# A fused patch-token, attention and head-FFN kernel on eight cores: VectorE's copies, casts, low parts and masks moved to ScalarE and GpSimd, tails paired, three token groups, every engine's order written anew

## The chip, the cores and the metric

One Trainium2 chip, eight cores, one program on all of them. Each core computes four of the 32 batch rows, and the keys of four shared rows (0 to 3) beside them. The metric is the device time of the slowest core in microseconds; the cores do not talk to each other.

## The reference

```
h  = gelu(unfold(x) @ Wtok + b)            # 4 tokens of 64 features per row, kernel 64x25, step 12
h  = concat([h, txt])                       # 132 positions x 64 features
h  = h + attn(layernorm(h), Wq, Wk, Wv)     # softmax(q k^T) v / 8
h  = h + ffn(layernorm(h), ...)             # of rows 0..3 its heads are taken
# ffn: 4 heads of 16 features, 4 experts each
sx = heads(h);  q, k, v = sx Wq[n,e], sx Wk[n], sx Wv[n]
att  = softmax(q k^T * 4 + causal mask);    o = att v, zero where sx == 0
gate = softmax(o Wgate + b over the experts);  mixed = sum_e gate_e o_e
hn = layernorm16(mixed + residual)
hx = relu(mask(hn W1 + b1)); hx = mask(hx W2 + b2);  f = layernorm16(hx + hn)
out = h + f * softmax over heads (f Wfg)
```

## The kernel before

Every engine has an in-order queue that is written out by hand; semaphores couple them. TensorE is `pe`, VectorE `dve`, ScalarE `act`, GpSimd `pool`, SyncE `sp`.

**Front.** Seven idle matmuls, then the convolution of the image into `banks[7]` (13 taps), a gelu on ScalarE, transposes of the text (`turn_tokens`), scores, softmax and values of the first attention in two groups of four rows (`center1`, `norm1`, `scores`, `exps`, `weigh`, `add_h1`), the second norm, and `heads_of`, which gives `sxT`.

**Split.** `project(b)` makes queries and keys of row b in fp32. They are split into three bf16 parts: `high` (ScalarE), `take_rest` (VectorE), `mid` (ScalarE), `low` (VectorE). SyncE (`send_parts`) and GpSimd (`send_keys`) copy these parts by DMA into `qstack[b]` and `kstack[b]`, six products under each other. SyncE issues 32 such transfers, GpSimd 16.

**Rows.** For each of four rows: `pass1(b, k)` makes scores in three pieces, `row_max` reduces them, `split_max` splits the maxima in three parts (two casts and two subtractions on VectorE), `turn_max` transposes them, `m_out` copies them, `send_maxima` sends them back as three more rows of `qstack` (rows 0 to 2), `pass2(b, n)` makes shifted scores of head n, `exp_main` takes the exponential, `weigh_b` multiplies with the values, `mask_out` (VectorE) multiplies with `nz` on the way out of PSUM, `turn_out` transposes and applies centring and gates. The last four positions of a row are its tail: `tail_scores`, `tail_max` (a mask added, then a maximum), `exp_tail`, `tail_turn`, `tail_weigh`, `mask_tail`, once per row.

**Token part.** Five tiles of positions (four rows and one tile of tails) in four groups, `C_TILES = ((0, 1), (1, 3), (3, 4), (4, 5))`. Steps per group: `c_gates1`, `c_gexp`, `c_mix`, `c_square1`, `c_var1`, `c_deviation1` (a power on GpSimd), `c_norm1`, `c_turn1`, `c_fxT`, `c_first`, `c_hidden`, `c_second`, `c_masked`, `c_center2`, `c_square2`, `c_var2`, `c_deviation2`, `c_head_gates`, `c_affine`, `c_hexp`, `c_result`, `send_out`. A table of times, `C_PLAN`, says at which point of the queues each step stands, and `keep_warm(n, bank)` (L1478) issues n idle matmuls of 128x512, 28 in the table `WARM` and five in `C_WARM`.

ScalarE needs the table of gelu once and then that of exp. Before the change two one-element activations load them early: `warm` at L762 (gelu) and L769 (exp).

Of the kernel before, what the change touches and what calls it, by code (L numbers as in the profile page):

```python
# [13 lines left out]
BF16 = mybir.dt.bfloat16  # L14
# [38 lines left out]
LAST = 2 * TAIL  # L53
# [25 lines left out]
C_BANKS = (5, 6, 0, 1)  # L79
# [3 lines left out]
C_PLAN = {  # L83
    "gates": (11.97, 15.997, 17.467, 20.05),
    "gexp": (12.03, 16, 18, 20.68),
    "mix": (12.033, 17.147, 18.03, 20.9),
    "square1": (13.967, 17, 20.053, 20.97),
    "var1": (13.997, 17.497, 20.65, 21.0),
    "deviation1": (16.997, 18.13, 20.653, 24.09),
    "norm1": (17.437, 18.1, 20.967, 26.197),  # L90
    "turn1": (17.53, 19.1, 21.22, 26.05),
    "fxT": (17.44, 19.073, 24.123, 26.82),
    "nonzero": (18.003, 21, 24.08, 26.83),
    "first": (18.997, 20.047, 24.12, 26.85),
    "hidden": (18.06, 21.05, 24.097, 27.05),
    "second": (19, 21.3, 26.227, 27.127),
    "masked": (20.62, 21.5, 26.227, 27.153),
    "center2": (20.9, 24.15, 26.23, 28.203),
    "square2": (21, 26.197, 26.93, 28.24),
    "var2": (24.083, 26.41, 26.9, 28.063),  # L100
    "deviation2": (24.156, 26.936, 27.01, 28.7),
    "head_gates": (26.2, 27.69, 28.063, 30),
    "affine": (26.197, 27.157, 28.2, 28.703),
    "hexp": (26.9, 28.237, 28.3, 28.73),
    "result": (26.847, 28.267, 28.8, 30.03),
    "send": (26.257, 26.87, 27.72, 28.27)}
# [20 lines left out]
NA = _columns(CA, ("ident", P), ("same", TG), ("wv2", P), ("hl_even", P), ("hl_odd", P))  # L127
# [1932 lines left out]
```

## Time and profile before

| | us |
|---|---|
| runs (three) | 108.56, 113.02, 108.44 |
| median | 108.56 |
| profiled execution, span of its slowest core (core 6) | 106.1 |
| spans of the other cores in it | 100.3 to 106.0 |
| busy on core 6: TensorE / VectorE / ScalarE / GpSimd | 88.4 / 64.1 / 39.4 / 33.0 |

No time is listed for the profiled execution alone: the table sets its span beside the median of the runs, which is 2.46 us more. A busy time counts an instruction from start to end, so a busy TensorE may run at either of its clocks.

### The profile page before, as it was taken

To read this page: it belongs to the slowest core of one execution; us is meant where nothing else is said; L and a number is where in the kernel's file an instruction comes from. 1 tells how busy PE (TensorE), PEld (TensorE's weight loads), DVE (VectorE), ACT (ScalarE), POOL (GpSimd) and SP (SyncE) were. 2 spreads that over 40 slices of the span, in tenths; PEclk is the share of its full clock that TensorE was granted. 3 is DMA by queue.
4 is the path that set the end of the run, shared out by engine and by line. 5 is a ranking of instruction groups with operands and counts; after the bars stand their busy time and mean duration, and the time that the engine had idled before them with its cause. 6 is when DMAs were issued, how large, how long until landed. Compare 5 with 4: busy or idle time off the path is not lost.

```text
span 106.1 us, 1721 instructions; the slowest of 8 cores (100.3 to 106.1 us)
## 1 busy us (share of the span) xinstructions
PE 88.4 (83%) x563; PEld 52.2 (49%) x567; DVE 64.1 (60%) x232; ACT 39.4 (37%) x115; POOL 33.0 (31%) x66
## 2 busy tenths in 40 slices
PE   5999789999889996964599999999997749997600
PEld 2582565767636674732423526736425424374400
DVE  5836734604650474499874565479679999236572
ACT  0526223600143547601244638535846241121310
POOL 7103510000060538995002500200030504367660
PEclk9999999999999999999655599999999996555555
DMA  2978000000000134443333100000000000000001
GB/s 49 273 164 310 2 0 0 0 6 0 0 3 0 26 89 117 107 103 83 88 83 87 49 8 0 8 0 0 6 0 0 0 3 0 0 0 12 0 12 26
DMA packets 7034, 4.55 MB, mean 43 GB/s; under 512 B 2220, under 2 KB 6761, under 8 KB 7026
## 3 DMA queue, kind: packets, MB, share of 16 engines
q1 hardware_dynamic: 5842, 3.52, 12.9%
q10 hardware_dynamic: 576, 0.62, 2.2%
q0 software_dynamic: 608, 0.31, 1.3%
q8 instruction: 4, 0.07, 0.3%
q14 instruction: 4, 0.03, 0.1%
HBM read 2.11 MB, written 0.14 MB: 21 GB/s over the span
## 4 chain that ended last, share of the span: by engine, by line
PE 58%; DVE 20%; ACT 9%; issue 5%; POOL 2%; DMA 2%; DVEq 0%; POOLq 0%
PE bank L1478 9%; PE bank L1732 4%; PE bank L1738 3%; PE bank L1761 3%; PE bank L1488 3%; PE bank L1835 3%; PE bank L1775 2%; DMA qstack<-mpartsT 2%; DVE mx L1200 2%; PE bank L1844 2%; ACT probs L701 2%; PE bank L1505 2%; PE bank L1543 2%; PE bank L1520 2%; PE bank L1709 2%
## 5 line engine op out<-in xcount | busy, mean ns | idle before, releaser
L595 POOL TENSOR_TENSOR rs<-var,half_neg 128x4 f32<-128x4 f32 (+1 forms) x8 | 9.3, 1171 | 22.0 <-DVE var L1301 18.9
L1478 PE MATMUL bank<-idle 128*128 128x512 bf16 x29 | 12.4, 557 | 2.1 <-DVE idle L973 1.2
L834 ACT ACTIVATE pT<-bank 128x512 f32<-128x512 f32 x16 | 9.2, 590 | 8.4 <-PE bank L1738 8.4
L627 POOL DMA_DIRECT2D kstack<-parts x16 | 8.3, 529 | 4.7 <-ACT parts L793 4.6
L1200 DVE TENSOR_REDUCE mx<-bank 128x4 f32<-128x512 f32 (+1 forms) x12 | 8.0, 684 | 2.8 <-PE bank L1713 2.8
L595 POOL TENSOR_TENSOR rstd<-var,half_neg 128x4 f32<-128x4 f32 x4 | 4.0, 1010 | 16.0 <-DVE var L1029 10.0
L1709 PE MATMUL bank<-kstack,qstack 96*128 96x64 bf16 (+1 forms) x64 | 5.6, 229 | 2.3 <-DVE mx L1200 1.6
L1732 PE MATMUL bank<-masks_sb 128*128 128x512 bf16 x16 | 7.1, 445 | 0.2 <-DMA qstack<-mpartsT 0.2
L1738 PE MATMUL bank<-qstack,kstack 99*128 99x512 bf16 (+1 forms) x16 | 7.1, 446 | 0.0
L1478 PEld LDWEIGHTS bank<-idle 128*128 128x128 bf16 x33 | 3.6, 127 | 5.8 <-issue 4.2
L649 POOL DMA_DIRECT2D qstack<-mpartsT x3 | 1.8, 613 | 14.8 <-ACT mpartsT L827 14.8
L1709 PEld LDWEIGHTS bank<-kstack,qstack 96*128 96x128 bf16 x64 | 4.0, 110 | 4.6 <-issue 2.9
L1188 DVE TENSOR_TENSOR rest<-bank,parts 128x396 f32<-128x396 f32 x4 | 2.3, 568 | 5.5 <-ACT parts L793 5.5
L1761 PE MATMUL bank<-pT,va 128*32 128x512 f32 x32 | 4.6, 645 | 0.6 <-issue 0.6
L1775 PE MATMUL bank<-k,u_sb 128*128 128x84 f32 x32 | 4.5, 283 | 0.0
L1775 PEld LDWEIGHTS bank<-k,u_sb 128*128 128x128 f32 x32 | 4.2, 197 | 0.6 <-DVE u_sb L1220 0.6
L1713 PE MATMUL bank<-masks_sb 128*128 128x256 bf16 (+1 forms) x12 | 4.4, 365 | 0.0
L1844 PE MATMUL bank<-w,fxT 64*128 64x80 f32 x10 | 3.4, 442 | 0.8 <-DVE zT L1327 0.8
L1835 PE MATMUL bank<-hT,fc_sb 65*64 65x128 f32 (+1 forms) x8 | 2.9, 463 | 1.1 <-DVE hT L1321 1.1
L1220 DVE TENSOR_TENSOR u_sb<-bank,nz 128x512 f32<-128x512 f32 x4 | 2.7, 686 | 1.7 <-PE bank L1761 1.7
L1193 DVE TENSOR_TENSOR parts<-rest,parts 128x396 bf16<-128x396 f32 x4 | 2.3, 571 | 2.4 <-ACT parts L798 2.4
L1844 PEld LDWEIGHTS bank<-w,fxT 64*128 64x128 f32 x10 | 2.5, 302 | 2.5 <-DVE zT L1327 2.0
(245 smaller groups left out, 199.5 us busy)
## 6 DMA issues: line engine op xcount, KB each, us to landing
qstack<-parts SPq DMA_DIRECT2D x24, 66.0 KB, 2.6
k<-in_c SPq DMA_DIRECT2D x1, 522.5 KB
masks_f<-in_masks SPq DMA_DIRECT2D x1, 264.0 KB, 3.6
kstack<-parts POOLq DMA_DIRECT2D x16, 16.5 KB, 2.4
text<-in_txt ACTq DMA_DIRECT2D x2, 128.0 KB, 4.3
tokw_sb<-in_tokw ACTq DMA_DIRECT2D x1, 224.0 KB, 3.3
tokw_sb<-in_tokw SPq DMA_DIRECT2D x1, 192.0 KB, 4.2
kA<-in_ca SPq DMA_DIRECT2D x1, 136.0 KB, 5.6
```

Of the source, the lines that this page charges most:

```text
L595: return pool.tensor_tensor(rs, var, half_neg[0:rows, 0:n], ALU.pow)
L627: pool.dma_start(kstack[b][in_stack(i)], parts[b][0:P:2, part, QH:PCOLS]).then_inc(keys_in[b], 16)
L834: act.activation(pT[b % 2][:, n, :], banks[2 + n % 2][:, :], ACT.Exp).then_inc(s_ex, 1)
L1200: dve.tensor_reduce(dst, banks[k % 2][:, :].rearrange("p (a t) -> p a t", t=keys), axis=AX, op=ALU.max).then_inc(s_p1_free, 1)
L1478: pe.matmul(bank[:, :], idle[:, 0:P], idle[:], start=True, stop=True)
L1709: pe.matmul(bank[:, i * keys:(i + 1) * keys], qstack[b][0:ROWS, n, cols], kstack[b][0:ROWS, n, 0:keys], start=(i == 0), stop=False)
L1732: pe.matmul(bank[:, :], ident_bf, mask_cols, start=True, stop=False)
L1738: pe.matmul(bank[:, :].rearrange("p (h q) -> p h q", h=NE // 2), kstack[b][0:rows, n, 0:MAIN], by_half(b, n, rows), start=False, stop=True ...
L1761: mm = pe.matmul(banks[4][HP * n:HP * (n + 1), :], va[:, b, n, :], pT[b % 2][:, n, :], start=True, stop=True)
L1775: mm = pe.matmul(bank[0:rows, e * OC:(e + 1) * OC], src, c("wo")[:, e * OC:(e + 1) * OC], start=True, stop=True)
L1835: pe.matmul(c_bank(g)[0:D, 0:n], fc_sb[:, D:2 * D], hT[:, g, 0:n], start=True, stop=True).then_inc(s_fc2, 1)
L1844: pe.matmul(dst, fxT[0:D, g, cols], w2[:], start=True, stop=False)
```

## The change

What it does, by place:

- **To ScalarE**: `widen_gmat`, `tok_keys`, `tok_scaled`, `tok_queries`, `tok_values`, `residual_weights`, `ffn_tables`, `residuals`, both casts of the maxima (`max_high`, `max_mid`), and a plain copy of the weighed row out of PSUM (`row_out`).
- **To GpSimd**: `cast_masks`, `scale_wq`, `center_weights`, `value_blocks`, `low` of rows 1 to 3, `norm1`, `norm2` and `add_text` of group 1, `tail_residuals`, the mask of rows 0 to 2 in place (`mask_row`), `c_norm1` and `c_nonzero` of groups 0 and 1.
- **Tails in pairs**: two rows' tails are one problem; the mask comes in by one more matmul, so `tail_max` is one reduction. Two rounds instead of four.
- **Three token groups**, `C_TILES = ((0, 2), (2, 4), (4, 5))`; the last tile is read straight from PSUM (`tile_of`) with no `tile_out`.
- **The last row in halves**: `exp_half`, `weigh_half`, `mask_half`.
- **The convolution** gives tokens down the partitions (14 taps with the bias as one, 64 columns moving instead of 32), so that the gelu writes them as their norm reads them and the transpose between the two goes; `tokens_down` regroups a copy beside that path.
- **Orders**: every queue is one written list. `load_gelu` is no longer called first, and `load_exp` no longer ahead of the first exponential. 57 idle matmuls instead of 33.

```diff
-C_TILES = ((0, 1), (1, 3), (3, 4), (4, 5))
+C_TILES = ((0, 2), (2, 4), (4, 5))
-C_BANKS = (5, 6, 0, 1)
+C_BANKS = (5, 6, 1)
...
+            def low(b):
+                pool.wait_ge(s_mid, b + 1)
+                pool.tensor_tensor(parts[b][:, 2, :], rest[b][:], parts[b][:, 1, :], ALU.subtract).then_inc(s_low[b], 1)
+            def mask_row(b):
+                pool.wait_ge(s_uev, b + 1)
+                pool.wait_ge(s_nz, 1)
+                u = u_sb[b % 2][:].rearrange("p (h t o) -> p h t o", h=NE // 2, o=2)
+                pool.tensor_tensor(u, u, nz[:, ROW_ORDER[b], 0:MAIN].unsqueeze(1).unsqueeze(3).broadcast_to([P, NE // 2, MAIN, 2]),
+                                   ALU.mult).then_inc(s_uc, 1)
...
+            def max_high(b):
+                act.wait_ge(s_p1_free, P1 * (b + 1))
+                act.activation(mparts[b][:, 0, :], mx[b][:], ACT.Copy).then_inc(s_mhigh, 1)
+            def max_mid(b):
+                act.wait_ge(s_mrest, b + 1)
+                act.activation(mparts[b][:, 1, :], mrest[b][:], ACT.Copy).then_inc(s_mmid, 1)
+            def row_out(b):
+                act.wait_ge(s_av, b + 1)
+                if b > 1:
+                    act.wait_ge(s_tT, b - 1)
+                act.activation(u_sb[b % 2][:], banks[4][:, :], ACT.Copy).then_inc(s_uev, 1)
...
-            act.wait_ge(s_warm, 1)
-            act.activation(warm[:, 1:2], warm[:, 0:1], ACT.Gelu)
-            square1(0)
...
+            square1(0)
+            widen_gmat()
+            tok_gelu()
+            turned(0)
...
-                dve.tensor_tensor(st_m[:], banks[7][:, 0:S], c("tmask"), ALU.add).then_inc(s_stm, 1)
-                dve.wait_ge(s_stm, b + 1)
-                dve.tensor_reduce(nmt[:], st_m[:], axis=AX, op=ALU.max, negate=True).then_inc(s_nmtd, 1)
+                dve.tensor_reduce(nmt[:], banks[7][:, 0:S], axis=AX, op=ALU.max, negate=True).then_inc(s_nmtd, 1)
...
+            def tile_of(tile):
+                if tile == ROW_TILES[B - 1]:
+                    return banks[4][:, 0:NE * OC].rearrange("p (e f) -> p e f", e=NE)
+                return o_tiles[:, tile]
...
+            def weigh_half(h):
+                b = B - 1
+                if h:
+                    pe.wait_ge(s_p1_free, P1 * B)
+                else:
+                    pe.wait_ge(s_oc, b)
+                cols = slice(h * (QCOLS // 2), (h + 1) * (QCOLS // 2))
+                for n in range(NH):
+                    pe.wait_ge(s_ex, NH * b + n + 1 + (h if n == NH - 1 else 0))
+                    mm = pe.matmul(row_bank(b, h)[HP * n:HP * (n + 1), cols], va[:, b, n, :], pT[b % 2][:, n, cols], start=True, stop=True)
+                mm.then_inc(s_av, 1)
```

ScalarE at the start of the program, before: the gelu (`tokT`) has its table from the second row on, and the table of exp comes right behind the tokens.

```order
L762 ACT_TABLE_LOAD
L762 ACTIVATE warm<-warm 128x1
L677 ACTIVATE sq<-xc 128x4x64
L766 ACTIVATE tokT<-bank,k 64x32
L768 ACTIVATE tok<-bank 16x128
L769 ACT_TABLE_LOAD
L769 ACTIVATE warm<-warm 128x1
```

ScalarE at the same place, now; `gmat` is `widen_gmat`, which waits for TensorE.

```order
L783 ACT_TABLE_LOAD
L783 ACTIVATE sq<-xc 128x4x64
L887 ACTIVATE gmat<-bank 64x64 x2
L874 ACT_TABLE_LOAD
L874 ACTIVATE tok<-bank 32x64
L788 ACTIVATE xnT<-bank 128x2x128
L894 ACTIVATE xnT<-bank 64x4x4 x2
L793 ACTIVATE zt<-bank 128x256
L799 ACTIVATE v_all<-bank 128x4x64
L783 ACTIVATE sq<-xc 128x4x64
L898 ACTIVATE k_xnT<-bank 64x32
L807 ACT_TABLE_LOAD
```

The load for gelu stands directly ahead of the gelu, and that of exp ahead of the first exponential. Two more loads stand later in this queue, one by `load_gelu` (L870) and one ahead of `exp_main(0, 0)` (L993): five instead of two.

GpSimd from the keys of row 0 to the first maxima, before (`parts` to `kstack` is `send_keys`, `nz` the mask of non-zero heads, `qstack` is `send_maxima`).

```order
L627 DMA kstack<-parts 16x4x132 x4
L590 COPY probs<-probs 128x16
L627 DMA kstack<-parts 16x4x132 x12
L658 TENSOR_SCALAR nz<-sxT 128x528
L649 DMA qstack<-mpartsT 3x8x256 x2
```

The same stretch, now; `masks_sb` is `cast_masks`, `parts` is `low` of rows 1 and 2.

```order
L694 DMA kstack<-parts 16x4x132 x4
L619 CAST masks_sb<-masks_f 128x532
L654 TENSOR_TENSOR parts<-rest,parts 128x396
L694 DMA kstack<-parts 16x4x132 x2
L593 COPY probs<-probs 128x16
L694 DMA kstack<-parts 16x4x132 x2
L654 TENSOR_TENSOR parts<-rest,parts 128x396
L694 DMA kstack<-parts 16x4x132 x3
L683 TENSOR_SCALAR nz<-sxT 128x528
L694 DMA kstack<-parts 16x4x132
L716 DMA qstack<-mpartsT 3x8x256
```

A cast and two subtractions now stand between the keys of row 0 and the first `send_maxima`; the keys of row 3 have moved behind `send_maxima(1)`.

TensorE's end, before: the second layers (L1835) and the centring (L1844, L1845) of the last three groups.

```order
L1835 MATMUL bank<-hT,fc_sb 64x256
L1828 MATMUL bank<-fxT,fc_sb 64x128
L1844 MATMUL bank<-w,fxT 128x80
L1845 MATMUL bank<-w,zT 128x80
L1844 MATMUL bank<-w,fxT 128x80
L1845 MATMUL bank<-w,zT 128x80
L1819 MATMUL bank<-kA,yn 64x128
L1835 MATMUL bank<-hT,fc_sb 64x128
```

TensorE's end, now (L1966 is `c_second`, L1974 and L1975 `c_center2`, L1951 `c_turn1`, L1593 idle matmuls).

```order
L1966 MATMUL bank<-hT,fc_sb 64x256
L1593 MATMUL bank<-idle 128x512 x2
L1974 MATMUL bank<-w,fxT 128x80
L1975 MATMUL bank<-w,zT 128x80
L1974 MATMUL bank<-w,fxT 128x80
L1975 MATMUL bank<-w,zT 128x80
L1951 MATMUL bank<-kA,yn 64x128
L1593 MATMUL bank<-idle 128x512 x2
L1960 MATMUL bank<-fxT,fc_sb 64x128
L1593 MATMUL bank<-idle 128x512 x2
L1966 MATMUL bank<-hT,fc_sb 64x128
L1593 MATMUL bank<-idle 128x512 x2
```

One group of 128 columns less stands there, and six pairs of idle matmuls stand between the steps behind the last `turn_out`.

## Rows read from the trace of the kernel before

**Rows 1.** The page: busy times, the granted clock in 40 slices, the chain by engine.

```profile
PE 88.4 (83%) x563; PEld 52.2 (49%) x567; DVE 64.1 (60%) x232; ACT 39.4 (37%) x115; POOL 33.0 (31%) x66
PEclk9999999999999999999655599999999996555555
...
PE 58%; DVE 20%; ACT 9%; issue 5%; POOL 2%; DMA 2%; DVEq 0%; POOLq 0%
```

**Rows 2.** Timeline, ScalarE, front: start, us, engine, line, operation, idle before and releaser.

```profile
8.33 0.27 ACT L768 ACTIVATE tok<-bank 16x128 f32<-16x128 f32 x1 [0.68 <-PE bank L1596]
8.62 1.28 ACT L769 ACT_TABLE_LOAD   x1
9.91 0.20 ACT L769 ACTIVATE warm<-warm 128x1 f32<-128x1 f32 x1
```

**Rows 3.** Timeline, front: the norm on VectorE and TensorE, the first projection.

```profile
10.12 0.42 DVE L1000 TENSOR_TENSOR xn<-xc,rstd 128x256 f32<-128x256 f32 x1 [0.72 <-POOL rstd L595]
...
33.94 0.69 PE L1662 MATMUL bank<-sxT,k 128*128 128x132 f32 x4
```

**Rows 4.** Timeline, SyncE's queue: its first and last of 32 stack transfers.

```profile
35.42 0.67 SPq L540 DMA_DIRECT2D qstack<-parts  x1
...
55.07 1.88 SPq L540 DMA_DIRECT2D qstack<-parts  x3
```

**Rows 5.** Timeline, VectorE: the split of the maxima, rows 0 and 1.

```profile
47.12 0.51 DVE L1206 CAST mparts<-mx 128x16 bf16<-128x16 f32 x1
47.66 0.17 DVE L1208 TENSOR_TENSOR mrest<-mx,mparts 128x16 f32<-128x16 f32 x1
47.87 0.60 DVE L1210 CAST mparts<-mrest 128x16 bf16<-128x16 f32 x1
...
52.52 0.17 DVE L1206 CAST mparts<-mx 128x16 bf16<-128x16 f32 x1
```

**Rows 6.** Timeline, GpSimd, the same stretch.

```profile
40.35 6.04 POOL L627 DMA_DIRECT2D kstack<-parts  x12
46.42 2.02 POOL L658 TENSOR_SCALAR nz<-sxT 128x528 f32<-128x528 f32 x1
```

**Rows 7.** Groups by form: GpSimd and VectorE.

```profile
L595 POOL TENSOR_TENSOR rs<-var,half_neg 128x8 f32<-128x8 f32 x2 | 3.3, 1638 | 6.7 <-DVE var L1301 5.6 <-DVE var L1333 1.2
L633 POOL TENSOR_TENSOR fo_g<-fo,k 128x64 f32<-128x64 f32 x3 | 0.9, 297 | 1.3 <-DVE hg L1350 0.8 <-DVE fo L1347 0.4
L633 POOL TENSOR_TENSOR fo_g<-fo,k 128x128 f32<-128x128 f32 x1 | 0.4, 411 | 0.7 <-DVE fo L1347 0.7
...
L1220 DVE TENSOR_TENSOR u_sb<-bank,nz 128x512 f32<-128x512 f32 x4 | 2.7, 686 | 1.7 <-PE bank L1761 1.7
```

**Rows 8.** Timeline, TensorE: first and second passes of the rows, last turn.

```profile
49.01 0.41 PE L1709 MATMUL bank<-kstack,qstack 96*128 96x64 bf16 x8
...
53.17 0.61 PE L1732 MATMUL bank<-masks_sb 128*128 128x512 bf16 x1
...
69.47 0.39 PE L1732 MATMUL bank<-masks_sb 128*128 128x512 bf16 x1 [0.18 <-DMA qstack<-mpartsT]
...
83.98 1.17 PE L1775 MATMUL bank<-k,u_sb 128*128 128x84 f32 x8
```

**Rows 9.** Timeline, the last tile's steps behind it, and the last step.

```profile
93.07 0.20 DVE L1307 TENSOR_TENSOR yn<-y,rs 128x64 f32<-128x64 f32 x1
...
99.20 0.71 PE L1844 MATMUL bank<-w,fxT 64*128 64x80 f32 x2 [0.38 <-DVE zT L1327]
...
103.94 0.28 DVE L1371 SCALAR_TENSOR_TENSOR res<-fo_h,hinv,h1c 128x64 f32<-128x64 f32 x1
```

**Rows 10.** Windows: stretch, busy us of PE, PEld, DVE, ACT, POOL; granted clock, DMA.

```profile
50.00:55.00 5.00, 3.52 (x28) 1.59 (x29) 4.35 (x16) 1.42 (x4) 0.37 (x1) 0.60 0.36 89
55.00:60.00 5.00, 4.80 (x30) 2.30 (x30) 2.01 (x7) 3.36 (x11) 2.15 (x3) 0.50 0.33 85
85.00:90.00 5.00, 3.43 (x15) 1.77 (x16) 4.64 (x21) 1.65 (x6) 1.02 (x2) 0.86 0.01 2
```

More of the change, by code:

```diff
@@ L158 @@
 V8 = Marks("sum inv r res")
-M4 = Marks("high rest mid low")
 class Names:
@@ new lines, in _ @@
+            exp_main(0, 0)
+            m_out(1)
+            exp_tail(0)
+            exp_main(0, 1)
+            exp_main(0, 2)
+            tok_xn2_turned(1)
+            tail_probs(0)
+            tail_queries(2)
+            square2(1)
+            exp_main(0, 3)
+            exp_main(1, 0)
+            max_high(2)
+            row_out(0)
+            max_mid(2)
+            exp_main(1, 1)
+            m_out(2)
+            exp_main(1, 2)
+            tail_queries(3)
+            tile_out(0)
@@ new lines, in _ @@
+            exp_main(1, 3)
+            row_out(1)
+            exp_main(2, 0)
+            exp_tail(1)
+            exp_main(2, 1)
+            max_high(3)
+            exp_main(2, 2)
+            max_mid(3)
+            tile_out(1)
+            exp_main(2, 3)
+            tail_probs(1)
+            turned2(1)
+            c_gexp(0)
+            row_out(2)
+            residuals()
+            m_out(3)
+            tile_out(2)
+            c_square1(0)
+            tile_out(3)
+            exp_main(3, 0)
@@ L1458, in _ @@
-            split(0)
+            center1(0)
+            variance1(0)
+            tok_center()
+            tok_variance()
+            norm1(0)
+            tok_norm()
+            center1(1)
+            maxima(0)
+            variance1(1)
+            tok_max(0)
+            tok_blocks(0)
+            attended(0)
+            add_text(0)
+            center2(0)
+            tok_h1(0)
+            variance2(0)
+            tok_center2(0)
+            tok_variance2(0)
+            norm2(0)
+            tok_norm2(0)
@@ new lines, in _ @@
+            tokens_down()
+            keep_warm(3, banks[6])
+            turn_tokens(0)
+            keep_warm(1, banks[6])
+            turn_keys()
+            make_z(0)
+            make_v(0)
+            scores(0)
+            keep_warm(1, banks[6])
+            tok_values()
+            tok_queries()
+            keep_warm(5, banks[6])
+            turn(0)
+            turn4(0)
+            tok_scores(0)
+            keep_warm(1, banks[3])
+            weigh(0)
+            tok_turn(0)
+            turn_tokens(1)
@@ new lines, in _ @@
+            pass1(2, 1)
+            pass1(2, 2)
+            pass2(1, 0)
+            weigh_b(0)
+            tail_weigh(0)
+            pass2(1, 1)
+            pass2(1, 2)
+            turn_max(2)
+            turn_out(0)
+            pass2(1, 3)
+            pass1(3, 0)
+            pass1(3, 1)
+            weigh_b(1)
+            tail_scores(1)
+            pass2(2, 0)
+            pass1(3, 2)
+            pass2(2, 1)
+            pass2(2, 2)
+            turn_out(1)
+            pass2(2, 3)
@@ new lines, in _ @@
+            tail_turn(1)
+            turn2(1)
+            turn_max(3)
+            weigh_b(2)
+            tail_weigh(1)
+            residuals()
+            turn_out(2)
+            turn_out(3)
+            pass2(3, 0)
+            pass2(3, 1)
+            pass2(3, 2)
+            c_turn1(0)
+            pass2(3, 3)
+            c_first(0)
+            weigh_half(0)
+            weigh_half(1)
+            turn_out(4)
+            c_second(0)
+            keep_warm(2, banks[7])
+            c_turn1(1)
@@ L1988, in laid_out @@
             wq[r, j, 2 * n + half::2 * NH] = h["L0_ffn_wq"][n, e].T
-            for t in range(LAST):
-                tmask[HP * n + half * 2 * LAST + 2 * t + j, S - LAST + t + 1:] = BIG
             wo[r, e, k] = center
```

1299 lines of the change are left out of this document (650 added, 649 removed).

## Prediction

> **What bounds the kernel now.** I read the page's head and its chain first. The span is 106.1 us; the chain that ended last is 58% TensorE, 20% VectorE and 9% ScalarE, while TensorE is busy for 83% [rows 1]. So TensorE's order and clock set most of the time, with VectorE in the gaps. The timelines then give five milestones: `project(0)` at 33.94 [rows 3]; the first `pass2` at 53.17 and the last `turn_out` from 83.98 to 85.15 [rows 8]; the last step ends at 104.22 [rows 9], and 1.9 us of output transfer follow. The windows give the clock: 0.60 in 50 to 55, 0.50 in 55 to 60, 0.86 in 85 to 90 [rows 10], and the 40 slices show about 53 to 61 at 1.2 GHz, 61 to 88 at 2.4 GHz, and the rest at 1.2 GHz again [rows 1]. The first 50 us read 9, but I take durations from their own rows, whatever the slice says. I work out each milestone for the changed order, all against the span of 106.1; the median of the runs lies 2.46 above it, and I carry that over.
>
> **Front, to `project(0)`: 33.9 becomes 34.2.** `load_gelu` is not called first, so the table of gelu is loaded (1.28 us [rows 2]) behind `widen_gmat`, with TensorE waiting for the tokens. The convolution ends 0.45 later than before (64 columns move instead of 32, two taps' worth of records more, about 0.12 us each), ScalarE's copies of `gmat` end at 8.75, the load at 10.05, the gelu at 10.3. On VectorE `tok_center` and `tok_variance` stand ahead of `norm1(0)` and wait for that gelu: the norm starts at 11.3 instead of 10.12 [rows 3]. One transpose and a copy of the tokens are gone, which gives part of that back: the first exponentials start at 17.8, where they did. Their own load (1.28) is behind `tok_scaled` at 16.5 and ends with the maxima. The first `weigh` then starts at 22.3, within 0.2 of before; `turn_tokens(1)`, `make_v(1)` and `make_z(1)` (some 2 us) have moved behind it, beside the second norm, where idle matmuls stood. Net +0.3, between -0.7 (idle matmuls short, norm ready) and +1.5 (both loads exposed).
>
> **Split and maxima, to the first `pass2`: 53.2 becomes 52.1.** Row 0's maxima come 1.3 us sooner, since `take_rest(3)` and `low(3)` no longer stand ahead of them on VectorE. Each of the two casts of row 0 took 0.51 and 0.60 on VectorE beside `nz`, but 0.17 in row 1 [rows 5, 6]; on ScalarE I count 0.2 and a handover of 0.06 each way, so a split costs about 0.9 in either place except that one, which saves 0.8. But row 1's stack still comes through SyncE: 32 issues from 35.42 to 56.95 [rows 4], 0.62 each, and row 1 now begins with its low part, which GpSimd makes behind row 0's keys, `cast_masks` and its wait for `mid(1)`. GpSimd's subtraction of 396 columns: 297 ns for 64 and 411 for 128 [rows 7] give 1.78 ns a column, so 0.89 us. SyncE stands idle from 40.5 to 41.9; row 1's stack lands at 49.1, and `pass1(1, 0)` starts there as before (49.01 [rows 8]). Then come the row's maxima. `send_maxima(0)` leaves GpSimd at 49.4 and lands near 51.8. So the split's gain is swallowed, and `pass2(0, 0)` gains 1.1. The fourth and fifth table load lie here: `load_gelu` near 43, covered by the wait for stack 0, and that of exp ahead of `exp_main(0, 0)`, where it delays the first exponential from 52.3 to 53.6; before, that one came at 54.24, so the queue is still ahead.
>
> **Rows, to the last `turn_out`: 85.1 becomes 81.5.** Two tail rounds are gone (their scores, mask, maximum, exponential, turn and weighing: about 2.5 us of TensorE and VectorE slots), and the wait for the maxima of row 2, which ended at 69.47 [rows 8], goes since `max_high` to `send_maxima(2)` are done some 6 us before `pass2(2, 0)` is. New on ScalarE are three `row_out` (0.59 each) and, behind each, `mask_row` on GpSimd: 512 columns at 1.78 ns make 1.1 us in place of VectorE's 0.69 [rows 7]. So weighing to `turn_out` takes 1.0 longer per row; TensorE has `pass2` and `pass1` in that gap for rows 0 and 1, and the tail's weighing and `residuals` for row 2. By hand along the four queues, with the short TensorE durations, `weigh_b(1)` comes at 63, `weigh_b(2)` at 68.7, `pass2(3, 0)` at 73.1; then `c_gexp(1)` waits for VectorE's gates until 75.5 with three exponentials behind it, the halves are weighed by 79.0, and `turn_out(4)` ends at 80.6. I add 0.9 for the stretch at 1.2 GHz, which before covered 8 us here.
>
> **Token part: 19.1 us from the last turn to the last step become 16.0.** Before, the last tile's norm waited until 93.07 behind groups 1 and 2, and its centring until 99.20 [rows 9]. Now the last tile is read from PSUM (0.45 of `tile_out` gone), there is one group less, and two norms and two `nonzero` run on GpSimd. In the new order, with the clock at 2.4 GHz, I get from 80.6: gates 81.7, y 83.9, norm 85.8, centring done 89.9, the last power 92.3, last step 94.1, which is 13.5 us. At 1.2 GHz throughout it is 19.5: each `c_second` of 256 columns costs 1.05 instead of 0.5, each pair of idle matmuls 0.86, and they now stand ahead of work that is ready. GpSimd has three powers of 1.64 or 1.02 per layer in a row [rows 7]. The clock fell at 88.9 before; falling there again leaves about half of the part slow, so 16.0.
>
> **The sum.** 106.1 - 3.6 (up to the last turn: +0.3 front, -1.4 split, -2.5 rows) - 3.1 (token part) = 99.4 of span, and 99.4 + 2.46 = **101.9 us**, 6% less than 108.56.
>
> **Where the Trainium skill speaks against it.** ScalarE's row shows a load of 1.28 us, with the tokens' copy ended at 8.60 and the next activation at 9.91, so nothing but the load lies between them [rows 2]; three more loads are 3.85 us, of which I put 2.4 on the path. The Trainium skill ("ScalarE: Activation LUTs", "What ACT_TABLE_LOAD costs") adds a drain of 1.38 us to each switch; by that the three would be 8 us, and the time about 2.8 us more, if the two exposed ones paid it. The trace does not show a drain, so the sum goes by the row.
>
> Beside GpSimd's `nz` VectorE's cast took 0.51 us and the subtraction with two inputs from SBUF between the two casts 0.17, as elsewhere [rows 5, 6]. The Trainium skill ("GPSIMD Engine Reference", "8. Key points") says that instructions with two SBUF inputs contend as well; by that each of VectorE's steps beside a `mask_row` would be longer, and the time by perhaps 1 us. The row does not bear it out, so it stays in the range.
>
> **The rivals.**
>
> *The clock stays up in the token part* (2.4 GHz to the end). For it: twelve idle matmuls stand there, six times two, instead of five. Against: the clock fell at 88.9 with 3.4 of 5 us busy [rows 10], and the waits for GpSimd's powers stay. The token part takes 13.5 to 14.5: 99.4 + 2.46 - 2 = 99.9, down to 98.5.
>
> *GpSimd becomes the bound.* Its `nz` costs 3.8 ns a column (2.02 us for 528 [rows 6]), twice what I took. At that price a low part is 1.5, the cast 2.0, a masked row 1.95. Between row 0's keys and `send_maxima(0)` that adds 2.3 us, all of it ahead of row 1's keys and of the maxima, and 0.85 for each of three masked rows, of which two hold up `turn_out`: +4.0 to +4.5, a time of 106. For it: twelve transfers already took 6.04 us there [rows 6]. Against: `fo_g` has the same form as the moved steps (two inputs, one result), `nz` has two comparisons.
>
> *Slower than before: the clock does not come back at 61.* Before, it was at 1.2 GHz from 53 to 61 and came back after TensorE had been busy for 4.80 of 5 us [rows 10]. Now TensorE waits near 49 for row 1's stack, near 51.8 for the maxima and near 53.6 for the table. If these holes keep it low until the rows are over, the 61 to 79 stretch, three quarters TensorE, takes about 9 us more: 111. It decides at about half of that stretch, from which on the gain of 6.7 is gone.
>
> *The change does not do what it says*: fillers in waits would be fillers ahead of ready work at four places (20.0, 31.8, 84.5, 88), worth 0.3 to 0.9 each, 1 to 2 us in sum; these are inside the range.
>
> **How the numbers follow.** The forecast, 100 to 104.5, has 0.58; the clock up at the end, 98.3 to 100, has 0.17; GpSimd as bound, 104.5 to 107, has 0.15; the clock staying down, above 108, has 0.06; what none of these foresees has 0.04. The range of 98.5 to 106.5 holds a little over 0.85. A measurement of this kernel can tell about 2% from no change, which is 106.4 and 110.7: faster 0.84, same 0.10, slower 0.06.
>
> **What would show it.** In the changed profile: five table loads, the second ending near 10 with the gelu right behind it, the fifth directly ahead of the first `pT`; the norm near 11.3; SyncE idle between row 0 and row 1; `low` on GpSimd at 0.9 and `mask_row` at 1.1; `pass2(0, 0)` near 52, the last `turn_out` near 81.5, the last step near 97.5. The forecast is wrong if GpSimd's steps cost double, if row 1's stack lands much after 49, or if the granted clock's low stretches are longer than 8 us in the middle.

## The result, and the profile after

| | before | after |
|---|---|---|
| median of five runs, us | 108.56 (107.86 to 113.02) | 94.98 (94.78 to 95.61) |
| span of the profiled execution's slowest core | 106.1 | 92.9 (core 2) |
| busy: TensorE / VectorE / ScalarE / GpSimd | 88.4 / 64.1 / 39.4 / 33.0 | 77.9 / 51.0 / 45.1 / 46.8 |

The ratio is 0.880, 95% interval 0.874 to 0.886, taken from undisturbed runs alone; in the profiled execution of after, one die's cores are some 1.9 us longer than the other's, which is far less than the difference. The forecast of 101.9, with 98.5 to 106.5, missed by 7 us. The run time of the profiled execution is 94.78, 1.9 over its span.

The page of after, as in [rows 1]: busy times, granted clock in 40 slices, chain by engine.

```profile
PE 77.9 (84%) x591; PEld 45.3 (49%) x596; DVE 51.0 (55%) x161; ACT 45.1 (49%) x133; POOL 46.8 (50%) x87
PEclk9999999999999999998556999999999999999955
PE 31%; POOL 21%; issue 17%; DVE 13%; ACT 7%; SPq 6%; DMA 3%; POOLq 0%; DVEq 0%
```

`PE` is TensorE, `DVE` VectorE, `ACT` ScalarE, `POOL` GpSimd. TensorE is as busy as before by share, but holds 31% of the chain instead of 58%. The slow stretch in the middle has three slices instead of four, and at the end only two are left of ten.

Timeline of after, core 2, the front: TensorE's idle matmuls and first projection, ScalarE's first two table loads and what follows each.

```profile
8.83 1.25 PE L1593 MATMUL bank<-idle 128*128 128x512 bf16 x5
9.41 1.28 ACT L874 ACT_TABLE_LOAD   x1
10.71 0.21 ACT L874 ACTIVATE tok<-bank 32x64 f32<-32x64 f32 x1
15.16 1.28 ACT L807 ACT_TABLE_LOAD   x1
16.45 1.16 ACT L807 ACTIVATE probs<-bank,nmax 128x132 f32<-128x132 f32 x4
28.70 0.69 PE L1767 MATMUL bank<-sxT,k 128*128 128x132 f32 x4 [0.17 <-ACT sxT L863]
```

Five idle matmuls take 1.25 us at 8.83. Before, five of them took 2.31 on core 6, and that core's long durations went on to 31 us. On seven of after's eight cores the five take 1.25 us, on core 3 2.19. So the changed kernel has TensorE at 2.4 GHz some 20 us earlier than that core, and `project(0)` starts at 28.70 instead of 33.94 [rows 3], although on this core the convolution waited 1.58 us for its weights.

The middle, TensorE's row 1 and row 0's first shifted score (L1838), and the last table load.

```profile
44.57 0.61 PE L1815 MATMUL bank<-kstack,qstack 96*128 96x64 bf16 x8 [1.68 <-DMA qstack<-parts]
47.95 0.63 PE L1838 MATMUL bank<-masks_sb 128*128 128x512 bf16 x1
49.19 1.28 ACT L993 ACT_TABLE_LOAD   x1
50.49 0.60 ACT L993 ACTIVATE pT<-bank 128x512 f32<-128x512 f32 x1
```

TensorE waits 1.68 us for row 1's stack; the matmul behind it is at 1.2 GHz. The windows, with the columns of [rows 10], show where the clock was low.

```profile
40.00:45.00 5.00, 3.16 (x30) 2.21 (x30) 2.97 (x11) 2.42 (x12) 4.56 (x7) 0.85 0.34 77
45.00:50.00 5.00, 5.00 (x31) 2.17 (x28) 2.81 (x8) 1.24 (x3) 1.94 (x3) 0.50 0.34 83
80.00:85.00 5.00, 4.83 (x25) 2.12 (x24) 2.77 (x10) 1.22 (x4) 4.08 (x4) 1.00 0.01 3
85.00:90.00 5.00, 1.85 (x10) 0.82 (x8) 4.37 (x25) 1.25 (x6) 3.86 (x8) 0.79 0.07 15
```

At the end the clock stays at 1.00 until 85, and TensorE has hardly any work left behind that. Last turn and last step, to be read beside [rows 8] and [rows 9]:

```profile
76.17 1.23 PE L1897 MATMUL bank<-k,u_sb 128*128 128x84 f32 x8
90.68 0.28 DVE L1494 SCALAR_TENSOR_TENSOR res<-fo_h,hinv,h1c 128x64 f32<-128x64 f32 x1
```

The same span, cut at the four milestones (profiled cores, us):

| segment | before | forecast | after |
|---|---|---|---|
| to `project(0)` | 33.9 | 34.2 | 28.7 |
| to `pass2(0, 0)` | 19.2 | 17.9 | 19.25 |
| to the end of the last turn | 32.0 | 29.4 | 29.45 |
| to the end of the last step | 19.1 | 16.0 | 13.6 |

Against the forecast the front is 5.5 us short, the token part 2.4, and the second segment 1.35 long: 6.5 us of span. The median lies 2.08 us above the span, where the forecast carried over 2.46.

### The profile page after: what moved, and what is told of

Same layout as the page of the kernel before. It is cut to its first block, busy times and chain, and to the rows that moved or that the text cites. A ratio compares the mean times of both kernels' runs of the same rounds, so it can differ in the third digit from the quotient of the medians.

```text
span 92.9 us, 1760 instructions; the slowest of 8 cores (89.8 to 92.9 us)
## 1 busy us (share of the span) xinstructions
PE 77.9 (84%) x591; PEld 45.3 (49%) x596; DVE 51.0 (55%) x161; ACT 45.1 (49%) x133; POOL 46.8 (50%) x87
## 4 chain that ended last, share of the span: by engine, by line
PE 31%; POOL 21%; issue 17%; DVE 13%; ACT 7%; SPq 6%; DMA 3%; POOLq 0%; DVEq 0%
POOL rs L599 6%; SPq L527 4%; PE bank L1593 3%; PE bank L1815 3%; PE bank L1838 3%; PE bank L1844 3%; DMA qstack<-parts 3%; PE bank L1897 2%; POOL kstack L694 2%; SPq L529 2%; POOL rstd L599 2%; PE bank L1867 2%; DVE om L1412 2%; PE bank L1819 2%; PE bank L1767 1%
## 5 line engine op out<-in xcount | busy, mean ns | idle before, releaser
L1593 PE MATMUL bank<-idle 128*128 128x512 bf16 x52 | 17.0, 430 | 1.8 <-DVE idle L1162 1.2
L599 POOL TENSOR_TENSOR rs<-var,half_neg 128x8 f32<-128x8 f32 (+1 forms) x6 | 8.6, 1435 | 4.9 <-DVE var L1424 4.2
L993 ACT ACTIVATE pT<-bank 128x512 f32<-128x512 f32 x15 | 8.7, 590 | 1.4 <-PE bank L1844 1.3
L1593 PEld LDWEIGHTS bank<-idle 128*128 128x128 bf16 x57 | 5.0, 107 | 6.8 <-issue 3.1
L1844 PE MATMUL bank<-qstack,kstack 99*128 99x512 bf16 (+1 forms) x16 | 6.6, 414 | 0.0
L1838 PE MATMUL bank<-masks_sb 128*128 128x512 bf16 x16 | 6.6, 410 | 0.0
L664 POOL TENSOR_TENSOR u_sb<-u_sb,nz 128x512 f32<-128x512 f32 x3 | 3.5, 1154 | 4.8 <-ACT u_sb L946 4.8
L1257 DVE TENSOR_REDUCE k_max<-bank 16x1 f32<-16x132 f32 x2 | 0.6, 282 | 7.2 <-PE bank L1692 7.2
L1608 PE MATMUL bank<-tokw_sb,xs 128*32 128x64 f32 x26 | 2.6, 271 | 1.6 <-DMA tokw_sb<-in_tokw 1.6
L599 POOL TENSOR_TENSOR k_rs<-k_var,half_neg 16x1 f32<-16x1 f32 (+1 forms) x3 | 1.8, 593 | 4.1 <-DVE k_var L1282 2.8
L1608 PEld LDWEIGHTS bank<-tokw_sb,xs 128*32 128x32 f32 x26 | 2.2, 143 | 2.7 <-DMA tokw_sb<-in_tokw 1.8
L678 POOL TENSOR_SCALAR fx_nz<-fxT 64x256 f32<-64x256 f32 x2 | 2.2, 1096 | 2.4 <-ACT fxT L1034 2.4
L1867 PE MATMUL bank<-pT,va 128*32 128x512 f32 x24 | 3.3, 605 | 0.0
```

What stands on the lines that cost most here:

```text
L599: return pool.tensor_tensor(rs, var, half_neg[0:rows, 0:n], ALU.pow)
L993: act.activation(pT[b % 2][:, n, :], banks[2 + n % 2][:, :], ACT.Exp).then_inc(s_ex, 1)
L1593: pe.matmul(bank[:, :], idle[:, 0:P], idle[:], start=True, stop=True)
L1608: mm = pe.matmul(banks[7][0:TK, 0:D], patch, tokw_sb[:, i, :], start=(i == 0), stop=(i == TAPS - 1))
L1838: pe.matmul(bank[:, :], ident_bf, mask_cols, start=True, stop=False)
L1844: pe.matmul(bank[:, :].rearrange("p (h q) -> p h q", h=NE // 2), kstack[b][0:rows, n, 0:MAIN], by_half(b, n, rows), start=False, stop=True ...
```

## The experiments

**Which part brings the clock up: the convolution's form, each way.** On the changed kernel:

```diff
-mm = pe.matmul(banks[7][0:TK, 0:D], patch, tokw_sb[:, i, :], ...)
+mm = pe.matmul(banks[7][0:D, 0:TK], tokw_sb[:, i, :], patch, ...)
```

> The changed kernel with the convolution's two operands swapped back: the weights stand still and 32 columns of image move, 28 times, as in the kernel before; the gelu reads a 32x32 piece twice, so the image tokens are wrong from there on. Theory 1 (the convolution with 64 columns moving is what brings TensorE to 2.4 GHz near 8 us): the idle matmuls behind it take 2.3 us for five instead of 1.25, the first projection starts near 33 instead of 28.7 on the slowest cores, and the time is 98.5 to 100 against 95.0. Theory 2 (the orders, the moved steps and the new idle matmuls behind the convolution bring the clock up): 94.5 to 95.5, at most 0.5 more. Theory 3 (the data's landing sets it, the convolution waited 1.6 us in the middle): no change either, and five idle matmuls in 1.25.

> The kernel before with only the convolution's operands swapped: the image stands still and 64 columns of weights move, 26 times; ScalarE's gelu becomes two of 32 partitions (0.3 us more), and the image tokens are wrong. Theory 1 (the form of the convolution raises the clock): the clock is up from about 9 us on all cores, the first projection starts near 29 instead of 28.7 to 35.1, and the time is 103.5 to 105 instead of 108.6. Theory 2 (orders and new idle matmuls do it): 108.3 to 109, with cores that differ in when the clock rises as before.

e1: 96.17 (94.62 to 96.31). The five idle matmuls take 1.87 to 2.32 us on seven cores, 1.25 on the eighth, but every core is at 2.4 GHz by 16 us, and the first projections start between 27.8 and 30.3. So the form of the convolution does raise the clock by 8 us, and is worth only about 1 us, as the idle matmuls behind it do the same some four us later. e2: 108.08 (105.38 to 112.60) against 110.94 (107.13 to 111.54) for the kernel before, measured beside it. Core 4 of e2, TensorE: five idle matmuls, then `make_z` (128x256) for group 0 and again for group 1.

```profile
7.94 1.25 PE L1479 MATMUL bank<-idle 128*128 128x512 bf16 x5
11.17 0.67 PE L1506 MATMUL bank<-xnT,gmat 128*128 128x256 f32 x2 [0.57 <-ACT xnT L682]
19.16 1.06 PE L1506 MATMUL bank<-xnT,gmat 128*128 128x256 f32 x2
```

The clock came up and was lost again at about 13. Seven of e2's eight cores have it up at 8 or 9, three (0, 2 and 3) still have it at 18, and `project(0)` starts between 28.4 and 32.8, where before's cores start between 28.7 and 35.1. In the kernel before, the swap alone is worth 2.9 us by the medians and 1.8 by the lowest runs, both inside the spread of its runs. Theory 1 holds for the raising, theory 2 for the keeping; the time is theory 2's.

**The idle matmuls.** Four kernels without some or all of them, and two of the kernel before, one with more, one with none; the seven ahead of the convolution stay everywhere, so "none" means these seven. The middle of the changed kernel has 13 (the expectation of e16 says 14):

```diff
-            keep_warm(5, banks[5])
-            keep_warm(3, banks[6])
...
-WARM = {'inputs': 7, 'text_keys': 5, 'token_norm': 0, 'token_queries': 2, 'probs': 0, ...
+WARM = {'inputs': 7, 'text_keys': 5, 'token_norm': 1, 'token_queries': 2, 'probs': 4, ...
```

> The changed kernel without its idle matmuls, but for the seven ahead of the convolution; nothing of the result is left out. Theory A (the idle matmuls hold the clock in the front and in the token part): the clock falls in the front and behind the last turn, and the time is 100 to 104. Theory B (the real work alone holds it, the idle matmuls stand in waits and cost nothing): 94.5 to 95.5. Theory C (they stand in front of ready work): 93 to 94.

> The changed kernel without the 25 idle matmuls between the convolution and the first projection; the seven ahead of it and the 25 behind it stay. Theory 1 (they hold the clock that the convolution brought up): the clock falls near 12, the first projection starts at 31.5 to 33 as without any idle matmul, and comes back behind it; the time is 98 to 100. Theory 2 (the front's gain is held by any part of them): 95 to 96.

> The changed kernel without the 14 idle matmuls between the first projection and the last turn; those of the front and of the end stay. Theory 1 (the holes at the maxima and at row 1's stack lose the clock on every core): 1.2 GHz from about 42 to 55 on all cores, 96.5 to 99. Theory 2 (it is lost there anyway, on some cores, with or without them): 95 to 96.5.

> The changed kernel without the twelve idle matmuls behind the last turn. Theory 1 (they hold the clock in the token part): it falls there to 1.2 GHz, the part takes 16 to 19.5 us instead of 13.6, and the time is 97.5 to 100. Theory 2 (the token part waits for VectorE and GpSimd, TensorE's clock counts little): 94.5 to 96.

> The kernel before with 58 idle matmuls instead of 33, put into its own waits (front 8 more, row 0's maxima and row 1's stack 10 more, token part 7 more); nothing else is changed. Theory 1 (the idle matmuls, by the clock, are most of what the change gained): every core has the clock up by about 13 us and most keep it past 45; the first projection starts at 29 to 30 on all cores, and the time is 99 to 103. Theory 2 (idle matmuls hold the clock only with the new convolution and the shorter orders): 105 to 108, with cores that differ by several us as before. Theory 3 (they stand in front of ready work at 1.2 GHz, 0.43 each): 109 to 112.

> The kernel before without its idle matmuls, but for the seven ahead of the convolution: the fourth corner beside the two kernels and the changed one without them (106.0). Theory 1 (the orders and moved steps alone are worth some 6 us at either clock, the idle matmuls the rest): 111 to 114. Theory 2 (the 33 idle matmuls of the kernel before gave it nothing): 110 to 111.5. Theory 3 (they cost it time): under 109.

| median, us | no idle matmuls | its own | 58 |
|---|---|---|---|
| order of before | 109.34 (108.25, 110.44) | 108.56 (33 of them) | 102.49 (100.46 to 104.34) |
| changed order | 106.02 (105.38 to 106.42) | 94.98 (57 of them) | |

Without the 25 of the front the changed kernel takes 105.08 (103.93 to 105.42), without the 13 of the middle 97.47 (96.36, 98.58), without the twelve at the end 97.56 in one run and 103.16 in the other, in which a core fell in the rows as described below. In the changed order the idle matmuls are worth 11.0 us; without those of the front alone 10.1 are lost, so the parts do not add up: the clock of a later stretch hangs on what came ahead of it. In the old order 58 of them are worth 6.9 (8.7 against the kernel before measured beside e5), and its 33 gave nothing that can be measured. All else in the change is worth 3.3 us where there are none (5.8 if e3 and e12 are each set against the kernel before measured beside them, 110.94 and 108.51), and 7.5 between e5 and after. By the lowest run of each kernel the four differences are 10.6, 7.8, 2.9 and 5.7. So the larger part of the gain is idle matmuls, and the rest pays more where they hold the clock. Theory 1 holds for e5 and e16, theory A for e3, theory 2 for e12, the last two with times a little outside what was said. For e7 theory 1 has the fall right and the price too low: `project(0)` starts at 31.8 to 34.2 and the clock comes back only between 36 and 50, which makes 105 where 98 to 100 was said. For e8 it holds for the fall and for the time of 97.56; the token part takes 14.6 to 16.4 where 16 to 19.5 was said.

No run takes apart what else changed: the tails in pairs, the three token groups, the halves of the last row, and the steps of the front and of the norms that moved. The segments say where it can lie. On the three cores of e5 whose granted clock is 1.00 from 35 to 86 (0, 2 and 6), `project(0)` to `pass2(0, 0)` takes 18.6 to 18.9 and on to the end of the last turn 29.4 to 29.7. In after, the five cores whose clock is up there (1, 4 to 7) take 17.4 to 18.0 and 29.2 to 29.5. Core 6 of e5, the first matmul of `pass2(0, 0)` and the last turn, and then core 6 of after:

```profile
49.21 0.39 PE L1733 MATMUL bank<-masks_sb 128*128 128x512 bf16 x1
77.55 1.06 PE L1776 MATMUL bank<-k,u_sb 128*128 128x84 f32 x8
45.09 0.39 PE L1838 MATMUL bank<-masks_sb 128*128 128x512 bf16 x1 [0.21 <-DMA qstack<-mpartsT]
73.06 1.23 PE L1897 MATMUL bank<-k,u_sb 128*128 128x84 f32 x8
```

That is 29.4 against 29.2: with the clock up, the rows of the old order take as long as those of the new one. The token part takes 16.2 to 17.3 in e5 and 13.6 in after; how much of that is its new order, and how much the clock, which on these three cores of e5 is at 0.50 from 88 on, no run separates.

e3, core 2: a stretch of the front, with the columns above.

```profile
20.00:25.00 5.00, 5.00 (x24) 3.46 (x23) 1.96 (x7) 0.60 (x3) 0.69 (x3) 0.50 0.01 3
```

and e7, the same stretch on core 7 and then on core 3, and eight products of the first `weigh` on either:

```profile
20.00:25.00 5.00, 5.00 (x19) 3.24 (x17) 0.45 (x2) 1.39 (x5) 2.25 (x5) 1.00 0.01 3
20.00:25.00 5.00, 5.00 (x19) 3.19 (x18) 1.12 (x5) 1.33 (x5) 1.60 (x4) 0.50 0.02 3
23.11 1.97 PE L1670 MATMUL bank<-v_all,probsT 128*128 128x65 f32 x8
22.25 1.97 PE L1670 MATMUL bank<-v_all,probsT 128*128 128x65 f32 x8
```

The column reads 1.00 on core 7 and 0.50 on core 3, but the same eight products take 1.97 us on both, against 1.11 in after (at 19.93, core 2). So both are at 1.2 GHz, and the 1.00 of core 7 is not the clock of these products; it is the same reading as that of before's core 6. Core 3 later, at 2.4 GHz by its durations too (a shifted score's 512 columns take 0.38 there):

```profile
70.00:75.00 5.00, 5.00 (x47) 2.88 (x42) 2.80 (x8) 4.07 (x12) 1.73 (x2) 1.00 0.00 0
```

TensorE is busy for 5.00 of 5.00 here as there, at either clock. A full busy column says nothing of the clock, and the granted clock in the front is to be believed only where durations agree with it.

e8 prices the token part. On core 0, at 1.2 GHz from about 79 on:

```profile
75.64 1.23 PE L1897 MATMUL bank<-k,u_sb 128*128 128x84 f32 x8
92.97 0.28 DVE L1494 SCALAR_TENSOR_TENSOR res<-fo_h,hinv,h1c 128x64 f32<-128x64 f32 x1
```

That is 17.3 from turn to last step against 14.5 in after: on this core the twelve are worth 2.8 us. On all cores of e8 but core 5, which had fallen before, the clock falls to 0.50 between 78 and 82. From the end of the last turn to that of the last step e8's cores take 14.6 to 16.4 us and after's all 13.6, so the twelve are worth 1.1 to 2.8.

**Table loads.** `load_gelu` first, `load_exp` right behind `tok_gelu`, both gone from the middle:

```diff
+            load_gelu()
             square1(0)
             widen_gmat()
             tok_gelu()
+            load_exp()
```

> The changed kernel with the table of gelu loaded first, that of exp right behind the gelu, and no load in the middle: two loads instead of five, all else in place. Theory 1 (a load costs its 1.28 us wherever its engine is waited for, and two of the three extra ones are waited for): the gelu starts at 9.4 instead of 10.7, the first exponentials 1.3 to 1.8 us sooner, the exponential of row 0 another 1.6 us sooner where the maxima allow it: 92 to 93.5 against 95.0. Theory 2 (the waits behind the loads take the room: row 1's stack and the maxima set the first shifted scores): only the front's 1.3 is left or nothing, 94 to 95.

In the execution in which no core lost its clock: 92.09, with spans of 87.7 to 90.2 instead of 89.8 to 92.9. The slowest core gains 2.7 us by three loads fewer and the fastest 2.1, so 0.7 to 0.9 each. But three of its four runs took 101.8 to 102.2, with one or two cores at 98.5 to 100.3 and the rest at 87 to 90. Core 4, ScalarE:

```profile
8.65 0.21 ACT L874 ACTIVATE tok<-bank 32x64 f32<-32x64 f32 x1
8.89 1.28 ACT L877 ACT_TABLE_LOAD   x1
13.53 1.16 ACT L807 ACTIVATE probs<-bank,nmax 128x132 f32<-128x132 f32 x4 [0.45 <-DVE nmax L1194]
```

The load of exp is hidden behind the tokens' copy, and the exponentials wait for the maxima, no longer for a table.

**The moved steps, put back.** `mask_out` of rows 0 to 2 on VectorE in place of `row_out` and `mask_row`; and `low(1)` to `low(3)`, `max_high` and `max_mid` on VectorE.

```diff
-            row_out(0)
-            mask_row(0)
             max_rest(2)
+            mask_out(0)
             max_low(2)
```

> The changed kernel with the masks of rows 0 to 2 back on VectorE, read from PSUM as before, instead of a copy on ScalarE (0.60) and a multiplication on GpSimd (1.15). Theory 1 (TensorE has other work in that gap, the move costs and gains nothing): cores whose clock stays up have the same spans as in the changed kernel, within 0.5, time 94.5 to 95.8. Theory 2 (weighing to turn is on the path, and VectorE's steps beside the masks are stretched): 1 to 2 us less, 93 to 94. Theory 3 (VectorE is the scarcer engine here, as the change assumes): 0.5 to 1.5 more, 95.5 to 96.5.

> The changed kernel with the low parts of rows 1 to 3 and both casts of the maxima back on VectorE. Theory 1 (the split's gain is swallowed by the stack of row 1, as forecast): the first shifted scores of row 0 start within 0.5 us of the changed kernel's 47.95 on a core with the same clock, time 94.5 to 96. Theory 2 (the moves are what shortened the middle): 0.5 to 0.6 more for each of six steps of VectorE before row 0's maxima are sent, 1.5 to 3 us later, 96.5 to 98.

e10: 94.17 and 94.54 where no core fell, 102.5 and 102.9 where one or two did. e11: 102.5 to 103.8, with at least one fallen core in every run; the other cores end at 89.1 to 93.7, as in after. In after the second matmul of `pass2(0, 0)` comes 17.6 behind `project(0)` on core 6, whose clock is up; in e11 17.0 behind on core 4 and 17.3 on core 2, and TensorE waits 0.2 to 0.5 us for row 1's stack instead of 1.0 to 1.7. So these moves to GpSimd and ScalarE gain nothing in either place. They cost VectorE something: its steps with two inputs from SBUF, beside GpSimd's `mask_row`, in after:

```profile
56.44 1.16 POOL L664 TENSOR_TENSOR u_sb<-u_sb,nz 128x512 f32<-128x512 f32 x1 [2.13 <-ACT u_sb L946]
56.49 1.13 DVE L1318 TENSOR_TENSOR mparts<-mrest,mparts 128x16 bf16<-128x16 f32 x1 [0.64 <-ACT mparts L940]
67.32 1.15 POOL L664 TENSOR_TENSOR u_sb<-u_sb,nz 128x512 f32<-128x512 f32 x1 [1.00 <-ACT u_sb L946]
67.49 1.94 DVE L1412 TENSOR_TENSOR om<-o_tiles,g 128x256 f32<-128x256 f32 x2
```

The same two in e10, where GpSimd has no mask:

```profile
57.16 0.17 DVE L1312 TENSOR_TENSOR mparts<-mrest,mparts 128x16 bf16<-128x16 f32 x1
68.12 1.07 DVE L1416 TENSOR_TENSOR om<-o_tiles,g 128x256 f32<-128x256 f32 x2
```

0.17 against 1.13 and 1.07 against 1.94.

Theory 1 holds for e10. For e11 theory 1 holds on the cores that did not fall; the time is that of the fallen ones, which neither theory had.

**The core that falls.** e8 and e11 were profiled with such a core. Core 0 of e11, and core 2 beside it: the turn of the tails (`turn_out(3)`, 16 positions).

```profile
67.75 1.27 PE L1905 MATMUL bank<-k,u_tail 128*16 128x84 f32 x8
66.72 0.76 PE L1905 MATMUL bank<-k,u_tail 128*16 128x84 f32 x8
```

On core 0 the granted clock in two stretches:

```profile
66.00:68.00 2.00, 2.00 (x19) 1.65 (x19) 1.97 (x3) 0.77 (x4) 0.59 (x1) 0.95 0.00 0
68.00:70.00 2.00, 2.00 (x13) 1.13 (x10) 1.06 (x4) 1.06 (x3) 0.85 (x1) 0.50 0.00 0
```

TensorE was busy for 2.00 of 2.00 on both sides. Ahead of the fall stood 3.4 us of small products (32 of the tails' weighing with 16 columns, the residuals with 32, the turn of the third row with 84). It is the same place on core 6 of e11 and core 5 of e8, and there the clock stays at 0.50 to the end, 30 us later: 99.7 to 101.5. Four kernels went after this, and three were run again.

```diff
-            keep_warm(2, banks[5])      # ahead of pass1(1, 0)
+            keep_warm(8, banks[5])      # e6; six in e9, e13, e14
...
+            keep_warm(2, banks[6])      # e9, ahead of tail_weigh(1) and again of residuals()
...
+                keep_warm({2: 2, 3: 3}.get(i, 0), bank)   # e13, e17: in turn_out
...
+            pass2(3, 0)                 # e14
             residuals()
             turn_out(2)
+            pass2(3, 1)                 # e14
             turn_out(3)
```

> The changed kernel with two table loads, and eight idle matmuls instead of two ahead of row 1's first pass, where TensorE waits 1.3 to 1.8 us for the stack. Theory 1 (that hole is where a core loses its clock, and with it up to 10 us): all cores at a mean granted clock of 0.95 or more, spans 87.5 to 90 on every core of every run, time 91 to 92.5, no run near 102. Theory 2 (the clock falls elsewhere, or by chance of the chip): again runs of 101 to 102 with one or two cores near 100.

> The changed kernel with two table loads, six idle matmuls instead of two ahead of row 1's first pass, and four new ones around the weighing of the second pair of tails, the place where in the kernel without idle matmuls at the end one core of eight fell to 1.2 GHz and stayed there. Theory 1 (the runs of 102 are one core that loses its clock in that stretch of small products, and four idle matmuls, 0.86 us, prevent it): every core's span 88.5 to 91 in every run, time 92 to 93.5, no run near 102. Theory 2 (it falls elsewhere, or the four are too few): again some runs of 101 to 103 with one core near 100.

> The changed kernel with two table loads, six idle matmuls instead of two ahead of row 1's first pass, two idle matmuls just ahead of the turn of the third row and three ahead of the turn of the tails (1.1 us in all). Theory 1 (the clock falls because the products from the tails' weighing to the tails' turn are small ones): no core falls near 68, every span 88.5 to 91.5, time 92.5 to 94. Theory 2 (it falls whatever stands there): one core near 100 in about half of the runs, as with four idle matmuls further ahead.

> The same with no idle matmuls in that stretch, but the first two shifted scores of the last row (512 columns each) moved in between: one ahead of the residuals, one ahead of the turn of the tails; ScalarE's copy of the last row's maxima moves ahead of that of the residuals. Theory 1: no core falls there, spans 87.5 to 90.5, time 91.5 to 93. Theory 2: one core near 100 in about half of the runs.

> The changed kernel once more, on the same chip as the two before. Theory 1 (it is as exposed as its variants and had luck five times): some runs of 102 to 105 with one core near 100 to 102. Theory 2 (its own timing keeps the clock in that stretch): all runs 94.5 to 96.

> The version with two table loads, the hole at row 1's stack filled and five idle matmuls inside the two turns, once more. If these prevent the fall: no core at 97 or more in any run, time 91 to 94. If the four runs were luck: a core near 100 in two or more of six runs.

> The changed kernel with two table loads alone, once more, beside it. If that version is exposed: a core near 100 in half of the runs or more, 101 to 103, the others at 91.5 to 93. If the first time was chance: no such run, 92 to 93.

| kernel | median, us | runs | with a core at 97 or more |
|---|---|---|---|
| changed kernel (and e15) | 94.98, 95.28 | 11 | 0 |
| two loads (e4 and e18) | 101.83, 101.48 | 10 | 7 |
| + hole filled (e6) | 102.61 | 4 | 3 |
| + four idle ahead (e9) | 97.90 | 6 | 3 |
| + five idle in the turns (e13 and e17) | 93.48, 93.68 | 10 | 0 |
| two shifted scores between (e14) | 103.26 | 4 | 4 |

The filled hole does its part: the granted clock of e6 is 1.00 from 15 to 80 us on all eight cores of its profile, where three cores of after dip between 40 and 50. It does not prevent the fall. Five idle matmuls inside the two turns do, on the evidence of ten runs of ten, against three of ten without (e4, e18) and four of ten with the hole filled but none inside the turns (e6, e9). The medians of that version are 93.5 and 93.7, beside 95.3 for the changed kernel measured with the first of them, a difference under 2% that also holds the three loads fewer; it is the fastest that holds in every run. e14 refutes the plain form of theory 1, that small products by themselves are what does it: with the twelve matmuls of two shifted scores (128 or 512 columns) moved in between, all eight cores of its profile fall, between 65 and 72. There TensorE had also gained a wait (0.28 us for ScalarE's copy of the maxima). Why the changed kernel, with the same products in the same order, fell in none of eleven runs is open; it arrives there with another distance from the middle's holes, and no run separates that.

## Why the prediction was wrong

**Front: the failed step.** "The first `weigh` then starts at 22.3, within 0.2 of before", net +0.3, came out at 19.30 and -5.2. The table loads and the norm (11.83 against 11.3) fell near the forecast; the exponentials were already 1.35 early (16.45 against 17.8). But every TensorE duration came from core 6 of before, which ran at 1.2 GHz until 31 us, while the page's clock row read 9 there. I wrote that I take durations from their own rows, and did, and then carried them over as if they were the instructions' own. They belonged to a clock: `make_z` 1.19 and 0.70, five idle matmuls 2.31 and 1.25, the first `weigh` 3.1 and 1.7. The other cores of before showed it: `project(0)` started at 28.68 on core 4, which had its clock up at 11.8, and at 35.08 on core 2. After's eight cores start it at 27.7 to 29.0, about where before's best core does. The spans of before go with it: 100.3, 101.6 and 102.7 on the three cores that start at 28.7 to 30.1, 104.2 to 106.1 on the five that start at 31.6 to 35.1. e3 and e7 confirm it: idle matmuls of the front out, 105 to 106.

**Split: right in mechanism, missed in size by a clock that fell.** `send_maxima(0)` left 15.0 us behind `project(0)` against 15.2 forecast, SyncE's stack was the late one, and the split's gain was swallowed, as e11 shows too. The segment took 19.25 instead of 17.9, since the profiled core lost its clock at the 1.68 us wait; on the five cores that kept it, it took 17.4 to 18.0.

**Rows: the number by luck.** 29.45 against 29.4, with `row_out` at 0.60 and `mask_row` at 1.15. But the 2.5 us were to come from two tail rounds less and a wait less, with 0.9 kept for a stretch at 1.2 GHz. The profiled core of before spent 8 us of its 32.0 at 1.2 GHz; on core 2 of before, whose granted clock is 1.00 from 55 to 80, the same segment takes 29.2, and in e5 29.4 to 29.7. After's cores take 29.2 to 29.7. So the gain of this segment follows the clock, and the two tail rounds less show none in it; whether other steps that now stand among the rows took up their room, no run tells.

**Token part: the likeliest case was the wrong one.** 13.6 is the rival's 13.5; "falling there again leaves about half of the part slow" did not happen before 85. e8 shows that the twelve idle matmuls did it: without them the clock falls near 80, and the part takes 14.6 to 16.4. I gave the rival 0.17, for one clock observation in the other kernel.

**Rivals.** GpSimd did not cost double: `low` 0.94, `cast_masks` 0.64, `mask_row` 1.15, `c_nonzero` 1.10. It holds 21% of the chain now, 9 of it by its powers. "Slower, the clock does not come back at 61" did not occur in the changed kernel, but its size was right: where a core stays at 1.2 GHz from 68 on, it is 9 to 12 us later.

**The two rules.** Behind each of four loads the next activation starts within 0.02 us of the load's end, so no drain shows; e4 prices a load at 0.7 to 0.9 us on the path. The Trainium skill ("ScalarE: Activation LUTs", "What ACT_TABLE_LOAD costs") adds a drain of 1.38 us to each; by an estimate from that figure e4 should have gained up to 8 us, and it gained 2.1 to 2.7. The other rule I set aside, from one short row beside `nz` [rows 5, 6], a GpSimd step with one input, where a mask has two. It was right: e10 shows steps of VectorE with two SBUF inputs 0.9 us longer beside GpSimd's masks. The Trainium skill ("GPSIMD Engine Reference", "8. Key points") says that such instructions contend; the trace agrees, with 1.13 against 0.17.

## What to carry to other kernels

Before a duration of TensorE is put into a sum, find out at which clock it was taken, from the idle matmuls or any repeated shape beside it, and look at the same shape on the other cores: a time that is the slowest of eight is set by the cores whose clock comes up late or falls. A core that happens to have its clock up also tells what an order is worth by itself, as core 2 of before does for the rows. A forecast for such a kernel needs two sums, one for each clock, and the number of idle matmuls in waits is then a first-order term, to be tested by removing all of them once. Moving elementwise work from VectorE to GpSimd was worth nothing here where TensorE or a DMA was the late one (e10, e11), and it stretched what stayed.

## What the runs showed of the hardware

- A TensorE that is busy for 5.00 of 5.00 us may be at either clock: e7, core 3, 0.50 in 20 to 25 and 1.00 in 70 to 75, with durations to match.
- The clock can fall while TensorE is busy for 2.00 of 2.00 us, during small products, and need not come back with 512-column products and all later work: core 0 of e11 stays at 0.50 from 68 to 101.
- The granted clock read 1.00 up to 30 us on before's core 6, and up to 35 us on core 7 of e7, while the durations from 9 us on were those of 1.2 GHz; the column read 0.50 for the like on core 2 of e3 and core 3 of e7.
- GpSimd, fp32: subtraction of 396 columns 0.94 us, a mask of 512 in place 1.15, two comparisons on 256 columns (64 partitions) 1.10, a cast of 532 columns 0.64.
